# The 4-bit activations of an attention and ternary-FFN kernel are transposed by the DMA crossbar instead of TensorE

## What was changed

The tiles before the last two of the program are rounded by VectorE from v in SBUF into q, a buffer of two. SyncE issues a transposing DMA from q to qt, also a buffer of two, and TensorE waits for that DMA before the FFN. The last two tiles keep the transposes of TensorE. The FFN of a tile comes one slot later (tile i-3 in the slot of tile i), as do the scaling, the addition of z and the store; z becomes a ring of six. The Hadamard product gets an explicit wait for the v of the tile before. On ScalarE z is kept ahead of the context splits of the slot, and some operations of VectorE change places.

```diff
+BY_DMA = NT * B - 2
+RING = 6
-        z = sb("z", [P, 4, D])
+        z = sb("z", [P, RING, D])
-        qt = sb("qt", [P, NC, P], BF16)
+        q = sb("q", [P, 2, D], BF16)
+        qt = sb("qt", [P, 2, NC, P], BF16)
...
+            def transpose_q(b, i):
+                sp.wait_ge(q_done, NT * b + i + 1)
+                if NT * b + i >= 2:
+                    sp.wait_ge(ffn_done, NT * b + i - 1)
+                sp.dma_start(qt[:, i % 2, :, :], q[:, i % 2, :], transpose=True).then_inc(qt_in[i % 2], 16)
...
-                    if s >= 3:
-                        sp.wait_ge(y_done, NT * b + s - 2)
-                        store_y(b, s - 3)
+                    if s >= 2 and not by_tensor(b, s - 2):
+                        transpose_q(b, s - 2)
+                    if s >= 4:
+                        sp.wait_ge(y_done, NT * b + s - 3)
+                        store_y(b, s - 4)
...
             def hadamard(b, i):
                 pe.wait_ge(ut_lo_done, NT * b + i + 1)
+                pe.wait_ge(v_done, NT * b + i)
...
             def ffn(b, i):
-                pe.wait_ge(qt_copied, NT * b + i + 1)
+                if by_tensor(b, i):
+                    pe.wait_ge(qt_copied, NT * b + i + 1 - BY_DMA)
+                else:
+                    pe.wait_ge(qt_in[i % 2], 16 * (NT // 2 * b + i // 2 + 1))
...
                 for i in range(5, NT):
                     attention(b, i, 0, 2)
                     transpose_u(b, i - 1)
-                    attention(b, i, 2, 2 + i)
-                    transpose_q(b, i - 2)
-                    attention(b, i, 2 + i, 3 * i + 3)
+                    attention(b, i, 2, 3 * i + 3)
                     hadamard(b, i - 1)
-                    ffn(b, i - 2)
+                    ffn(b, i - 3)
 
                 transpose_u(b, NT - 1)
                 if not last:
                     item(b + 1, 0)
-                    transpose_q(b, NT - 2)
                     hadamard(b, NT - 1)
+                    ffn(b, NT - 3)
                     item(b + 1, 1)
+                    item(b + 1, 2)
                     ffn(b, NT - 2)
-                    transpose_q(b, NT - 1)
-                    item(b + 1, 2)
                     item(b + 1, 3)
+                    item(b + 1, 4)
                     ffn(b, NT - 1)
-                    item(b + 1, 4)
...
+            def round_q(b, i):
+
+                dve.wait_ge(inv_done, NT * b + i + 1)
+                nc.vector.tensor_scalar(q_scale[:, i:i + 1], h_top[:, i, 1:2], h_inv[:, i, 0:1], QMIN, ALU.mult,
+                                        ALU.mult).then_inc(q_scale_done, 1)
+                dve.wait_ge(v_done, NT * b + i + 1)
+                if NT * b + i >= 2:
+                    dve.wait_ge(qt_in[i % 2], 16 * (NT // 2 * b + i // 2))
+                nc.vector.tensor_scalar(q[:, i % 2, :], v_low, BIAS, QPOS, ALU.subtract, ALU.min).then_inc(q_done, 1)
```

More of the change, by code:

```diff
@@ L53, in item_of_tile, with by_tensor @@
     return next(k for k, (key, first, end) in enumerate(ITEMS) if key == j and first <= P * i < end)
+def by_tensor(b, i):
+    return NT * b + i >= BY_DMA
 def has_diagonal(k):
@@ L187, in build @@
         qt_copied = sem("qt_copied")
+        q_done = sem("q_done")
+        qt_in = [sem(f"qt_in{i}") for i in range(2)]
         q_scale_done = sem("q_scale_done")
@@ L263, in batch @@
                         load_x(b + 1, s)
-                    if s >= 3:
-                        sp.wait_ge(y_done, NT * b + s - 2)
-                        store_y(b, s - 3)
+                    if s >= 2 and not by_tensor(b, s - 2):
[3 more added lines that the diff above has]
+                        store_y(b, s - 4)
+                sp.wait_ge(y_done, NT * b + NT - 1)
+                store_y(b, NT - 2)
                 if last:
@@ L360, in hadamard, with transpose_last_q @@
                 last.then_inc(had_done, 1)
-            def transpose_q(b, i):
+            def transpose_last_q(b, i):
                 pe.wait_ge(v_done, NT * b + i + 1)
@@ L368, in ffn @@
             def ffn(b, i):
-                pe.wait_ge(qt_copied, NT * b + i + 1)
+                if by_tensor(b, i):
+                    pe.wait_ge(qt_copied, NT * b + i + 1 - BY_DMA)
+                else:
+                    pe.wait_ge(qt_in[i % 2], 16 * (NT // 2 * b + i // 2 + 1))
                 pe.wait_ge(y_scaled, NT * b + i)
                 for c in range(NC):
-                    last = nc.tensor.matmul(ps_ffn[:], qt[:, c, :], w_t[:, c, :], start=(c == 0), stop=(c == NC - 1))
+                    last = nc.tensor.matmul(ps_ffn[:], qt[:, i % 2, c, :], w_t[:, c, :], start=(c == 0), stop=(c == NC - 1))
                 last.then_inc(ffn_done, 1)
@@ L384, in weight_transposes @@
                 pe.wait_ge(w_tern_done, NC)
-                pe.wait_ge(qt_copied, 1)
                 for c in range(NC):
@@ L412, in batch @@
                 item(b, 9)
-                attention(b, 2, 0, 3)
-                transpose_q(b, 0)
-                attention(b, 2, 3, 9)
+                attention(b, 2, 0, 9)
                 if first:
@@ L420, in batch @@
                     weight_transposes()
-                else:
-                    ffn(b, 0)
                 for i in range(3, 5):
-                    transpose_u(b, i - 1)
-                    item(b, i + 7)
+                    if i == 3:
+                        item(b, i + 7)
+                        transpose_u(b, i - 1)
+                    else:
+                        transpose_u(b, i - 1)
+                        item(b, i + 7)
+                    attention(b, i, 0, 3 * i + 3)
+                    hadamard(b, i - 1)
                     if first and i == 3:
                         pe.wait_ge(wt_copied, 2)
-                        ffn(b, 0)
-                    attention(b, i, 0, i + 1)
-                    transpose_q(b, i - 2)
-                    attention(b, i, i + 1, 3 * i + 3)
-                    hadamard(b, i - 1)
-                    ffn(b, i - 2)
+                    ffn(b, i - 3)
                 for i in range(5, NT):
@@ L447, in batch @@
                     item(b + 1, 0)
-                    transpose_q(b, NT - 2)
                     hadamard(b, NT - 1)
+                    ffn(b, NT - 3)
                     item(b + 1, 1)
+                    item(b + 1, 2)
                     ffn(b, NT - 2)
-                    transpose_q(b, NT - 1)
-                    item(b + 1, 2)
                     item(b + 1, 3)
+                    item(b + 1, 4)
                     ffn(b, NT - 1)
-                    item(b + 1, 4)
                 else:
-                    transpose_q(b, NT - 2)
+                    ffn(b, NT - 3)
+                    transpose_last_q(b, NT - 2)
                     hadamard(b, NT - 1)
                     ffn(b, NT - 2)
-                    transpose_q(b, NT - 1)
+                    transpose_last_q(b, NT - 1)
                     ffn(b, NT - 1)
@@ L497, in keep_z @@
                 act.wait_ge(att_done, NT * b + i + 1)
-                if not (isinstance(b, int) and b == 0 and i < 4):
-                    act.wait_ge(y_done, NT * b + i - 3)
-                nc.scalar.activation(z[:, i % 4, :], ps_att[i % 2][:], ACT.Identity, bias=mv[:, i, 0:1]).then_inc(z_done, 1)
+                if NT * b + i >= RING:
+                    act.wait_ge(y_done, NT * b + i - RING + 1)
+                nc.scalar.activation(z[:, (NT * b + i) % RING, :], ps_att[i % 2][:], ACT.Identity, bias=mv[:, i, 0:1]).then_inc(z_done, 1)
             def square(b, i):
                 act.wait_ge(z_done, NT * b + i + 1)
-                nc.scalar.activation(junk[:], z[:, i % 4, :], ACT.Square, bias=neg_mean[:, i:i + 1],
+                nc.scalar.activation(junk[:], z[:, (NT * b + i) % RING, :], ACT.Square, bias=neg_mean[:, i:i + 1],
                                      accum_out=z_sq[:, i:i + 1]).then_inc(sq_done, 1)
@@ L592, in batch @@
                     square(b, i - 1)
+                    keep_z(b, i)
                     if not last:
@@ L595, in batch @@
                             split_kt(b + 1, n)
-                    keep_z(b, i)
                 if last:
@@ L677, in butterfly @@
                 dve.wait_ge(z_done, NT * b + i + 1)
-                nc.vector.scalar_tensor_tensor(out=u[:, i % 2, 0:HD], in0=ps[:, 0:HD], scalar=mean, in1=z[:, i % 4, HD:D],
+                nc.vector.scalar_tensor_tensor(out=u[:, i % 2, 0:HD], in0=ps[:, 0:HD], scalar=mean, in1=z[:, (NT * b + i) % RING, HD:D],
                                                op0=ALU.subtract, op1=ALU.add).then_inc(u_done, 1)
-                nc.vector.scalar_tensor_tensor(out=u[:, i % 2, HD:D], in0=ps[:, 0:HD], scalar=mean, in1=z[:, i % 4, HD:D],
+                nc.vector.scalar_tensor_tensor(out=u[:, i % 2, HD:D], in0=ps[:, 0:HD], scalar=mean, in1=z[:, (NT * b + i) % RING, HD:D],
                                                op0=ALU.add, op1=ALU.subtract).then_inc(u_done, 1)
@@ L698, in row_scale @@
```

(61 more changed lines are left out.)

## What the kernel has to compute

```python
def _L0_xattn_ref(Q, K):
    scores = jnp.einsum('btd,bsd->bts', K, K)
    mask = jnp.tril(jnp.ones((Lq, Lq), dtype=scores.dtype))
    scores = scores * mask[None, :, :]
    Q_proj = jnp.einsum('bts,bsd->btd', scores, Q)
    return Q + Q_proj

def _L0_ffn_ref(x, weight):
    H = jnp.asarray(_hadamard(IN_FEATURES))
    xh = x @ H
    xq = _quantize_activations(xh)         # 4 bits, one scale per row
    wq = _ternary_quantize_ste(weight)     # -1, 0, 1 times one scale per row
    return jnp.einsum('bsi,oi->bso', xq, wq)

x = x + _L0_xattn_ref(_layernorm(x, axis=-1), ctx_1024)
x = x + _L0_ffn_ref(_layernorm(x, axis=-1), L0_ffn_weight)
```

## The kernel as it stood

| | before |
|---|---|
| time, median of 3 runs | 309.21 us |
| the profiled execution, its own time | 307.99 us |
| its span in the profile | 306.2 us |
| TensorE (PE) busy | 290.8 us, 95% |
| VectorE (DVE) busy | 211.2 us, 69% |
| ScalarE (ACT) busy | 156.9 us, 51% |
| GpSimd (POOL) busy | 176.9 us, 58% |
| TensorE's share of the chain that ended last | 87% |
| largest DMA queue | 26.02 MB, 24.4% of 16 engines |

### Profiler output for the unedited kernel

One profiled execution on the slowest core, in us unless ns is written; L12 is line 12 of the kernel. 1 busy time (PEld: TensorE's weight loads), 2 busy tenths in 40 slices (PEclk: granted clock), 3 DMA queues, 4 the chain that ended last, 5 costly groups with the idle time before them and its releaser, 6 DMA issues.

```text
span 306.2 us, 4912 instructions
## 1 busy us (share of the span) xinstructions
PE 290.8 (95%) x1672; PEld 237.1 (77%) x1672; DVE 211.2 (69%) x476; ACT 156.9 (51%) x293; POOL 176.9 (58%) x371
## 2 busy tenths in 40 slices
PE   3999899999999999999999999999999999999973
PEld 3888777777868888877878888877886888877760
DVE  2987879855666688776476588866576669766454
ACT  4567776644444365565344456564443445654331
POOL 0687867877696044877776313887767604533223
PEclk9999999999999999999999999999999999999997
DMA  7992002211014800232102920211201000010002
GB/s 233 383 386 89 35 3 69 69 71 69 34 69 143 306 2 0 77 117 84 36 34 72 312 100 0 71 69 70 71 34 70 36 0 2 15 55 36 34 34 104
DMA packets 14857, 26.73 MB, mean 87 GB/s; under 512 B 1648, under 2 KB 2032, under 8 KB 14832
## 3 DMA queue, kind: packets, MB, share of 16 engines
q1 hardware_dynamic: 14400, 26.02, 24.4%
q10 hardware_dynamic: 432, 0.39, 0.4%
HBM read 18.02 MB, written 8.39 MB: 86 GB/s over the span
## 4 chain that ended last, share of the span: by engine, by line
PE 87%; POOL 4%; DVE 3%; ACT 2%; issue 2%; DMA 1%
PE ps_att L338 32%; PE ps_item L306 27%; PE ps_ffn L372 9%; PE ps_had L357 5%; PE ps_ut L348 4%; PE ps_had L358 4%; PE ps_qt L365 2%; POOL w_below L919 2%; DMA kt_raw<-ctx_dram 1%; PE ps_had L306 1%; PE ps_item L316 1%; ACT a_hi L488 1%; PE ps_item L323 1%; PE ps_item L321 1%; DVE a_lo L655 1%
## 5 line engine op out<-in xcount | busy, mean ns | idle before, releaser
L338 PE MATMUL ps_att<-x_hi,a_hi 128*128 128x512 f32 x144 | 59.7, 415 | 0.0
L338 PE MATMUL ps_att<-x_hi,a_lo 128*128 128x512 f32 x144 | 58.3, 405 | 0.0
L338 PE MATMUL ps_att<-x_lo,a_hi 128*128 128x512 f32 x144 | 57.4, 398 | 0.0
L488 ACT ACTIVATE a_hi<-ps_item,rstd 128x512 fp32r<-128x512 f32 (+3 forms) x45 | 26.3, 584 | 52.0 <-DVE ps_item L648 36.9
L513 ACT ACTIVATE v<-ps_had,round_up,h_inv 128x512 f32<-128x512 f32 x31 | 24.2, 780 | 47.3 <-DVE h_inv L698 47.3
L901 POOL TENSOR_SCALAR floor_sq<-z_sq 128x1 f32<-128x1 f32 x32 | 7.9, 248 | 67.4 <-ACT junk L504 67.2
L678 DVE SCALAR_TENSOR_TENSOR u<-ps_att,mv,z 128x256 f32<-128x256 f32 x32 | 15.4, 482 | 41.5 <-ACT z L500 41.1
L909 POOL TENSOR_TENSOR y<-y,z 128x512 f32<-128x512 f32 x31 | 39.8, 1283 | 5.0 <-DVE y L714 5.0
L306 PE MATMUL ps_item<-kt_hi 128*128 128x512 f32 (+3 forms) x172 | 40.2, 355 | 1.9 <-DVE a_lo L655 1.9
L655 DVE SCALAR_TENSOR_TENSOR a_lo<-ps_item,rstd,a_hi 128x512 fp32r<-128x512 f32 (+3 forms) x45 | 27.8, 618 | 19.7 <-ACT a_hi L488 19.3
L500 ACT ACTIVATE z<-ps_att,mv 128x512 f32<-128x512 f32 x32 | 22.0, 688 | 31.2 <-PE ps_att L338 30.9
(11 more groups left out here) (104 smaller groups left out, 590.4 us busy)
## 6 DMA issues: line engine op xcount, KB each, us to landing
kt_raw<-ctx_dram SPq DMA_DIRECT2D x32, 256.0 KB, 5.9
out_dram<-y SPq DMA_DIRECT2D x32, 256.0 KB, 2.0
x_raw<-x_dram SPq DMA_DIRECT2D x31, 256.0 KB, 4.6
w_raw<-weight_dram SPq DMA_DIRECT2D x4, 256.0 KB, 7.1
x_raw<-x_dram ACTq DMA_DIRECT2D x1, 256.0 KB, 3.8
mask<-mask_dram ACTq DMA_DIRECT2D x1, 64.0 KB, 4.9
ident<-ident_dram ACTq DMA_DIRECT2D x1, 64.0 KB, 5.3
had<-had_dram SPq DMA_DIRECT2D x1, 64.0 KB, 6.8
```

The costliest lines, as they stand in the source:

```text
L338: last = nc.tensor.matmul(ps_att[i % 2][:], l[:, at:at + P], r[:, j, :], start=(n == 0), stop=(n == 3 * i + 2))
L488: nc.scalar.activation(hi, ps, ACT.Copy, scale=rstd[:, j:j + 1]).then_inc(item_hi, 1)
```

## Timing with the edit

New time over old: 0.9751, so faster.

The changed kernel takes 301.48 us (median of 4 runs, 300.68 to 301.54) against 309.05 us (308.41 to 309.46) for the kernel before: a ratio of 0.9751, 95% interval 0.9727 to 0.9775. That is 7.6 us less, and 0.0223 to 0.0273 of 309.05 is 6.9 to 8.4 us. The profiled executions differ less, as that of the kernel before was 1.1 us under its median: 307.99 us with a span of 306.2 us before, 301.54 us with 299.8 us after. The mean granted clock was 0.994 to 1.000 in the runs of both kernels, so it doesn't explain the difference.

What follows compares the result with a forecast made beforehand. The prediction took TensorE to bound the kernel where the change acts: 309.2 us less 7.2 for the transposes, less 1.5 for waits saved, plus 1.0 for new waits, gives 301.5 us, range 299.0 to 308.0.

Steps and rivals of the forecast that it cites:

- TensorE bounds the kernel, and what leaves it shortens the end: Within a batch, TensorE's attention, transposes, Hadamard product and FFN follow without a gap; whatever leaves shortens the end directly.
- A group is worth the 0.24 us that it shows in the chain, 7.2 us in all: On TensorE, 30 of 32 groups of four bf16 transposes leave, at 0.24 us each: 7.2 us less.
- The waits for v and qt give back 1.5 us, new short waits of the items and the last tile cost 1.0 us: TensorE's waits for ScalarE's v and VectorE's qt, 2.6 us, shrink by 1.5; new short waits add 1.0 us.
- The FFNs, the items and the tail only change places: In the new order the FFNs, the items and the tail only move; no time was added or taken for them.
- The copy fits its window: SyncE's crossbar transfer of a 128 KB tile takes 2 to 6 us; windows about 12 us mid-batch, some 6 at batch end.
- The way to the slower side: Copy of 10 us, say, holds the last two FFNs at three batch ends: 24 us, about 325 us; chance slower 0.16.

## Review

### Why the prediction was right

The main cause of the gain is that 30 groups of four bf16 transposes left an engine that is busy nearly all the time. The forecast priced a group at 0.24 us from the chain of waits, 7.2 us in all. Measured: with the new order but all transposes on TensorE the kernel took 308.84 us, as before (308.75); with the same order and no transposing of those 30 tiles in any way it took 301.40 us. The difference, 7.44 us, is 0.248 us a group. The changed kernel took 301.48 us where 301.5 was forecast. That it came within 0.02 us is luck: two terms of the forecast were off and nearly cancelled, as the second and third points below show.

Point by point:

- *TensorE bounds the kernel, and what leaves it shortens the end.* Right within a batch. Where nothing else changed, over the last four tiles of a batch, each tile came 0.32 to 0.35 us sooner. At the batch ends other engines set the pace for a moment: there TensorE waited 1.03 to 1.04 us for a_lo, and its share of the chain that ended last fell from 87% to 70%.
- *A group is worth the 0.24 us that it shows in the chain, 7.2 us in all.* Too small, by about 0.04 us. In the kernel before, the 22 attention matmuls around a group took 5.12 us, in one piece they take 5.02, so the interruption itself costs 0.10 us more. Over a whole batch the estimate is 0.28 us a group: a gain of 1.87 us and 0.39 us of longer waiting at the batch end, over eight groups. What reached the end is less, 0.248 us, near the 0.24 of the forecast.
- *The waits for v and qt give back 1.5 us, new short waits of the items and the last tile cost 1.0 us.* The saving was right in size, the new waits were priced too low. TensorE's wait for v fell by 1.4 us (2.1 to 0.7), and that for qt stayed at 0.5 us. But its waits for a_lo and for y rose by 2.6 us together (1.9 to 3.3 and 0.3 to 1.5), and all its listed waits from 11.3 to 13.7 us, where the forecast had them fall by 0.5. In the profiled executions the first z also begins 1.2 us later than before (23.27 against 22.07 us), ahead of any crossbar copy; the kernel without copies shows it too (23.09), and its reason isn't settled. The profiled spans differ by 6.4 us, the medians of the runs by 7.6 us (7.3 us against the 19 later runs of the kernel before).
- *The FFNs, the items and the tail only change places.* Right for the time: the order alone moved nothing (ratio 1.0008, 0.9993 to 1.0023). In the last batch z of the last tile began 7.19 us earlier than before, but the end came 6.4 us earlier; one FFN more (0.88 us) stands behind it now.
- *The copy fits its window.* Right, by a bound that held: 2 to 6 us were allowed, and it landed in 2.4 us (median; 4.1 at most). From the issue to the first weight load that reads the copy, the windows in the second batch were 7.0 to 10.4 us for its first six tiles, not 12, and 5.0 and 5.9 us for its last two, where 6 us were forecast. TensorE never waited for a copy.
- *What the forecast left unsaid* is how much the later FFN matters. With the crossbar but the old order the kernel took 310.34 us, 1.6 us more than before: TensorE waited nine times for a copy, 9.4 us in all. So the transposes carry the gain and the later FFN keeps it. Which of the other moved operations the later FFN needs beside it wasn't separated.
- *The way to the slower side*, a copy of 10 us or so, didn't come. Four copies in place of one put it to the test: 307.93 us, with 11.2 us of waits in six places, most of them at the batch ends, where the forecast had put them.

The Trainium skill, "DMA: Bandwidth & Descriptors", section "Rules for kernel authors", advises to issue a DMA early, compute meanwhile and wait for its semaphore late. This case agrees: the same 30 copies gave 310.34 us where TensorE came to nine of the FFNs before the copy had landed (at one of them 1.5 us after the issue), and 301.48 us where each FFN came 5.0 us or more after it.

### What to carry to other kernels

Where one engine is busy 95% of the time and the chain of waits has no gap, a piece of that chain is worth about its time in the chain: 0.24 us for four overlapped transposes, not four times the 0.219 us that one shows as its own duration. Look at its neighbours as well: where the transposes had cut a run of matmuls in two, taking them out saved 0.34 us. And look for the place where another engine becomes the limit, as it took a part back here. Moving work to a DMA trades that time for a latency, so look in the timeline for the instant the input is ready and the instant the result is used; if the distance is under one landing, delay the consumer by one stage first, with one more buffer. To learn what a transfer costs, run once without it and once with it several times: here one copy of each tile was free, and four were not.

### What the hardware showed that I had not expected

The crossbar copy of 128 KB is no lighter than a plain one. SyncE needs 1.196 us to issue it (median), against 0.432 us for a context load of 256 KB:

```profile
L271 SPq DMA_TRANSPOSE qt<-q x30: 1191/1196/2097, 36.9 to 283.4; - x30
```

```profile
L256 SPq DMA_DIRECT2D kt_raw<-ctx_dram x32: 394/432/707, 0.7 to 170.1; - x32
```

Both are of the kernel after (duration ns min/median/max, first and last start). In the DMA queue's row of the kernel with four copies, and of the kernel with none:

```profile
q1 hardware_dynamic: 79680, 41.77, 54.2%
```

```profile
q1 hardware_dynamic: 14400, 26.02, 25.2%
```

A copy is 544 packets ((79680 - 14400) / 120) of 0.131 MB in all. Its share of the 16 engines: 0.542 x 306.9 us less 0.252 x 299.8 us is 90.8 us for 120 copies, 0.76 us each. The plain transfers take 75.5 us for 26.02 MB, 0.38 us for 0.131 MB: half as much. The Trainium skill, "Advanced Engine Details and Errata", section "X-Bar Transpose (TRN2)", says that transpose DMAs are as fast as regular ones on trn2. The measured engine time here is twice that of the plain transfers per byte, and that decides for copies of this shape; for the end it made no difference.

Nor did VectorE gain from reading the tile in SBUF instead of PSUM: the rounding took 417 ns in the median (q from v) where it had taken 414 ns (qt from ps_qt). At the three batch ends it took 1.12 to 1.13 us, each time beside an operation of GpSimd:

```profile
154.58 1.30 POOL L919 TENSOR_TENSOR kt_lo<-kt_raw,kt_hi 128x512 fp32r<-128x512 f32 x1
155.02 1.13 DVE L728 TENSOR_SCALAR q<-v 128x512 bf16<-128x512 bf16 x1
```

The other 27 took 0.41 to 0.42 us. The three long ones end 0.27 to 0.28 us after kt_lo ends, and so do the three of 0.60 to 0.61 us in the kernel with the crossbar and the old order; no rounding out of PSUM in the kernel before took over 0.43 us. The kernel without copies has them too (1.13 to 1.15 us), so the copies aren't the reason. What holds them up was not isolated. They lie in the chain ahead of the items for which TensorE waits 1.03 to 1.04 us, so placing the rounding clear of kt_lo might be worth up to 0.7 us at each batch end, 2.1 us in all. That is an estimate from these rows, and no run tried it.
